# Second attention layer weighed with the probabilities stationary, its rows transposed one round later, output on two queues, router in two pieces

**Trace summary.** How to read it: one execution, slowest core, us unless ns; L and a number is a source line. 1 busy time by engine, 2 the same in 40 slices (tenths; PEclk the granted TensorE clock), 3 DMA queues, 4 the chain that set the end, 5 groups by cost and what they waited for, 6 DMA issues and landing times.

```text
span 183.9 us, 4757 instructions
## 1 busy us (share of the span) xinstructions
PE 166.2 (90%) x1766; PEld 123.4 (67%) x1766; DVE 156.2 (85%) x288; ACT 129.4 (70%) x237; POOL 93.4 (51%) x128
## 2 busy tenths in 40 slices
PE   7998998999979998999999999879999999999910
PEld 2755675566456666868788788657888888888800
DVE  4886999989997998699989998999969997766890
ACT  3548687677959795697898598277879788889000
POOL 6499967896988635799099749700003000000030
PEclk9999999999999999999999999978999999999995
DMA  4376341234131200022208400000291010000002
GB/s 113 105 194 150 96 145 27 47 118 138 33 101 47 71 4 4 4 82 72 74 26 290 152 0 0 0 0 4 75 336 50 0 57 4 0 0 0 2 0 57
DMA packets 16310, 12.29 MB, mean 67 GB/s; under 512 B 2920, under 2 KB 12944, under 8 KB 16288
## 3 DMA queue, kind: packets, MB, share of 16 engines
q1 hardware_dynamic: 14672, 11.28, 20.9%
q10 hardware_dynamic: 1616, 0.72, 1.4%
HBM read 10.91 MB, written 0.56 MB: 62 GB/s over the span
## 4 chain that ended last, share of the span: by engine, by line
PE 47%; DVE 20%; POOL 12%; ACT 10%; issue 7%; DMA 1%; DVEq 0%; ACTq 0%; POOLq 0%
PE probsT_ps L971 11%; DVE h_lo L1218 6%; PE scores_ps L765 4%; PE scores_ps L948 4%; PE scores_ps L950 4%; PE scores_ps L949 4%; PE probsT_ps L887 3%; POOL r_buf L1508 3%; PE dve_ps L971 3%; ACT probs L605 3%; POOL xn L1485 3%; ACT h_hi L597 2%; POOL w_lo L1497 2%; DVE probsT L1230 2%; POOL vals L1403 2%
## 5 line engine op out<-in xcount | busy, mean ns | idle before, releaser
L605 ACT ACTIVATE probs<-scores_ps,bias_cols 128x512 f32<-128x512 f32 x64 | 44.0, 694 | 13.7 <-PE scores_ps L950 11.6
L1218 DVE TENSOR_TENSOR h_lo<-probs,h_hi 128x512 fp32r<-128x512 f32 x64 | 44.6, 734 | 8.4 <-ACT h_hi L597 8.2
L597 ACT CAST h_hi<-probs 128x512 fp32r<-128x512 f32 x64 | 38.0, 623 | 0.0
L1525 POOL TENSOR_TENSOR rstd<-ve,neg_half 128x2 f32<-128x2 f32 (+1 forms) x3 | 2.8, 926 | 57.0 <-DVE ve L1257 57.0
L948 PE MATMUL scores_ps<-y2T_hi,w_hi 128*128 128x512 f32 (+1 forms) x66 | 26.0, 394 | 0.3 <-ACT probs L605 0.3
L949 PE MATMUL scores_ps<-y2T_lo,w_hi 128*128 128x512 f32 (+1 forms) x66 | 25.4, 385 | 0.0
L950 PE MATMUL scores_ps<-y2T_hi,w_lo 128*128 128x512 f32 (+1 forms) x66 | 25.4, 385 | 0.0
L971 PE MATMUL probsT_ps<-h_hi,w_hi 128*128 128x512 f32 (+1 forms) x48 | 19.1, 398 | 2.5 <-DVE h_lo L1218 2.5
L1103 DVE TENSOR_REDUCE top<-scores_ps 128x16 f32<-128x1024 f32 (+1 forms) x16 | 17.4, 1085 | 2.8 <-PE scores_ps L725 1.6
L971 PE MATMUL probsT_ps<-h_lo,w_hi 128*128 128x512 f32 (+1 forms) x48 | 18.7, 389 | 0.0
L971 PE MATMUL probsT_ps<-h_hi,w_lo 128*128 128x512 f32 (+1 forms) x48 | 18.4, 384 | 0.0
(11 more groups left out here) (174 smaller groups left out, 349.2 us busy)
## 6 DMA issues: line engine op xcount, KB each, us to landing
vals<-gates_dram SPq DMA_DIRECT2D x16, 256.0 KB, 5.2
raw_sb<-in_L_xattn_e_w SPq DMA_DIRECT2D x8, 256.0 KB, 3.0
x_sb<-in_L_xattn_e_w SPq DMA_DIRECT2D x8, 256.0 KB, 2.9
res<-in_x SPq DMA_DIRECT2D x8, 64.0 KB
ctx_sb<-in_ctx ACTq DMA_DIRECT2D x2, 256.0 KB, 5.7
spread<-keysT SPq DMA_DIRECT2D x32, 16.0 KB
out<-x_sb SPq DMA_DIRECT2D x8, 64.0 KB
x_sb<-in_x SPq DMA_DIRECT2D x1, 256.0 KB, 3.1
```

The lines of the kernel that those rows point to most:

```text
L597: nc.scalar.copy(h_hi[:, n % (2 * FC), :], h_raw[:, n % 4, :]).then_inc(h_hi_ready, 1)
L605: nc.scalar.activation(h_raw[:, n % 4, :], up_bank(n), ACT.Gelu, bias=bias_cols[:, i:i + 1]).then_inc(gelu_ready, 1)
L1218: nc.vector.tensor_tensor(h_lo[:, slot, :], h_raw[:, n % 4, :], h_hi[:, slot, :].bitcast(F32), ALU.subtract).then_inc(h_lo_ready, 1)
```

**Timings so far.**

| | before |
|---|---|
| time, median of 3 (lowest to highest) | 185.62 us (185.2 to 186.72) |
| profiled execution: time, span | 185.62 us, 183.9 us |
| TensorE (PE) busy | 166.2 us, 90% |
| VectorE (DVE) busy | 156.2 us, 85% |
| ScalarE (ACT) busy | 129.4 us, 70% |
| GpSimd (POOL) busy | 93.4 us, 51% |

**Task.**

```python
x = ln1(x + attn(x, x, x, causal=True))            # 16 heads of 8
x = ln2(x + attn(x, encoder_output, encoder_output))
x = ln3(x + moe(x))
def attn(q_in, k_in, v_in):
    scores = einsum('bqhd,bkhd->bhqk', Q, Kp) / sqrt(8)
    a = softmax(scores)
    o = einsum('bhqk,bkhd->bqhd', a, V).reshape(Bq, Sq, Dm)
    return o @ wo + bo
def moe(xf):                                         # 8 experts, FF 512, two chosen
    topw, topi = top_k(softmax(xf @ rw + rb), 2); topw = softmax(topw)
    combine = zeros((T, E)).at[arange(T)[:, None], topi].add(topw)
    h = gelu(einsum('td,edf->etf', xf, w1) + b1)
    eo = einsum('etf,efd->etd', h, w2) + b2
    return einsum('etd,te->td', eo, combine)
```

**Patch.** In the second layer the probabilities become the stationary operand and the values, with two columns of ones behind each pair of heads, the moving one. The result then has tokens on partitions; VectorE inverts 128x16 sums and multiplies by them, TensorE transposes the rows a round later and ScalarE copies them out before the projection, which writes the other half of its bank. GpSimd clears less of the values and writes the ones columns instead (not shown). In all even rounds the transposes of the normalized rows come after the next scores, and the query product after the transposes of the probabilities. Half of the output tiles are issued by ScalarE. The second half of the second chunk's router moves behind two remainders of the next step.

```diff
@@ -260,6 +263,12 @@
 
+        weighed_rows = dve_ps[:, 0:2 * HP * PW].rearrange("p (n v) -> p n v", v=PW)
+
+        def project_bank(p):
+
+            return dve_ps[:, 0:2 * D] if p < LPAIRS else dve_ps[:, 2 * D:4 * D]
+
         def projected(t):
...
@@ -427,8 +436,8 @@
                 sp.wait_ge(y_ready[p], 1)
-                for tile in range(i, i + n):
-                    sp.dma_start(out_half[tile // 2, tile % 2], y3[:, tile, :]).then_inc(stored, 16)
+                for tile in range(i, i + n, 2):
+                    sp.dma_start(out_half[tile // 2, 0], y3[:, tile, :]).then_inc(stored, 16)
             sp.wait_ge(stored, 16 * TILES)
...
@@ -499,6 +508,13 @@
                                          bias=col[f"b{n}"][:], scale=col[f"g{n}"][:]).then_inc(yT_ready, 1)
+
+            def mix_copy(t):
+                p = projected(t)
+                if p is not None and p >= LPAIRS:
+                    act.wait_ge(mixT_ready, p - LPAIRS + 1)
+                    act.wait_ge(proj_ready, p)
+                    nc.scalar.copy(mixedT[:].rearrange("p l t -> p (l t)"), dve_ps[:, 0:2 * P]).then_inc(mixT_copied, 1)
 
...
@@ -562,11 +578,18 @@
                     side_stage(t)
-                else:
+                elif t % 2 == 1:
                     side_stage(t)
                     queries(t)
-                if t % 2 == 0:
+                if t == 0:
                     probsT_copy(t)
+                    exponentials(t)
+                elif t % 2 == 0:
+                    mix_copy(t)
+                    yT_copy(t - 1)
+                    side_stage(t)
+                    probsT_copy(t)
+                    queries(t)
                     exponentials(t)
...
@@ -578,12 +601,12 @@
                     exponentials(t)
-                    yT_copy(t)
                     probsT_copy(t)
                 if t == 0:
                     load_context(0)
                     load_context(1)
                 w1_leading(t)
+            mix_copy(UNITS)
             probsT_copy(UNITS)
...
@@ -608,6 +631,7 @@
             gelu(0)
+            mix_copy(UNITS + 2)
             gelu(1)
...
@@ -628,6 +652,11 @@
                     router_exp(1, 1)
+
+            for p, (i, n) in enumerate(PARTS):
+                act.wait_ge(y_ready[p], 1)
+                for tile in range(i + 1, i + n, 2):
+                    act.dma_start(out_half[tile // 2, 1], y3[:, tile, :]).then_inc(stored, 16)
 
...
@@ -772,13 +801,24 @@
 
+            def mix_transpose(t):
+                p = projected(t)
+                if p is not None and p >= LPAIRS:
+                    pe.wait_ge(mixed_ready, p + 1)
+                    for l in range(2):
+                        mm = nc.tensor.transpose(dve_ps[:, l * P:(l + 1) * P], mixed[:, l, :], ident[:])
+                    mm.then_inc(mixT_ready, 1)
+
             def project(t):
                 p = projected(t)
                 if p is not None:
-                    pe.wait_ge(mixed_ready, p + 1)
+                    if p < LPAIRS:
+                        pe.wait_ge(mixed_ready, p + 1)
+                    else:
+                        pe.wait_ge(mixT_copied, p - LPAIRS + 1)
                     pe.wait_ge(w_in[p // LPAIRS, "o"], 16)
                     for l in range(2):
-                        mm = nc.tensor.matmul(dve_ps[:, l * D:(l + 1) * D], mixedT[:, l, :], wqkvo[p // LPAIRS, "o"][:],
+                        mm = nc.tensor.matmul(project_bank(p)[:, l * D:(l + 1) * D], mixedT[:, l, :], wqkvo[p // LPAIRS, "o"][:],
                                               start=True, stop=True)
...
@@ -841,20 +881,12 @@
                 else:
-                    for b in range(PB):
-                        t_ = slice(b * HK, (b + 1) * HK)
-                        for par in range(2):
-                            for g in range(GROUPS):
-                                hp = 2 * g + par
-                                first = hp * VW - par * 2 * HD
-                                nc.tensor.matmul(out_rows(g, b), flat(b)[:, first:first + VW], pairT[:, hp, :, t_],
-                                                 start=(par == 0), stop=(par == 1), skip_group_check=True)
-                    for par in range(2):
-                        for g in range(GROUPS):
-                            mm = nc.tensor.matmul(
-                                o[g * 32:(g + 1) * 32, 2 * P:4 * P].rearrange("p (l t) -> p l t", l=2),
-                                ones_win[:, 1 - par:3 - par, :].rearrange("p n v -> p (n v)"),
-                                pairT[:, 2 * g + par], start=(par == 0), stop=(par == 1), skip_group_check=True)
+                    for l in range(2):
+                        for hp in range(HP):
+                            for b in range(PB):
+                                t_ = slice(b * HK, (b + 1) * HK)
+                                mm = nc.tensor.matmul(weighed_rows[t_, l * HP + hp], pairT[:, hp, l, t_],
+                                                      vals[:, PB * q + b, hp, 0:PW], start=True, stop=True, skip_group_check=True)
                 mm.then_inc(pv_ready, 1)
...
@@ -908,6 +940,9 @@
                 scores(t)
+                mix_transpose(t)
+                if t % 2 == 0:
+                    xn_transpose(t - 1)
                 if t == 0:
...
@@ -922,15 +957,15 @@
                         logits(u)
-                if t > 0:
+                if t % 2 == 1:
                     queries(t)
                 probs_transpose(t)
+                if t % 2 == 0 and t > 0:
+                    queries(t)
                 project(t)
                 if t == OFFSET_ROUND:
                     await_side(pe, OPEN_V)
                     offset(1, dve_ps[:, 0:D])
-                if t < UNITS - 1:
-                    xn_transpose(t)
 
...
@@ -997,6 +1032,7 @@
             xn_transpose(UNITS - 1)
+            mix_transpose(UNITS)
             probs_transpose(UNITS)
...
@@ -1004,6 +1040,7 @@
             up_part(1, HALF, HALF)
+            mix_transpose(UNITS + 2)
             up(2)
...
@@ -1081,7 +1118,7 @@
                         dve.wait_ge(res_ready, q + 1)
-                    nc.vector.tensor_tensor(summed[:], dve_ps[:, 0:2 * D].rearrange("p (l d) -> p l d", l=2),
+                    nc.vector.tensor_tensor(summed[:], project_bank(p).rearrange("p (l d) -> p l d", l=2),
                                             res[:, n, 2 * q:2 * q + 2, :], ALU.add).then_inc(summed_ready, 1)
...
@@ -1127,6 +1164,16 @@
                     dve.wait_ge(pv_ready, p + 1)
+                    if p >= LPAIRS:
+                        nc.vector.reciprocal(share[:], weighed_rows[:, :, 2 * HD:PW]).then_inc(rsum_ready, 1)
+                        dve.wait_ge(rsum_ready, p + 1)
+                        if p > LPAIRS:
+                            dve.wait_ge(mixT_ready, p - LPAIRS)
+                        nc.vector.tensor_tensor(mixed[:].rearrange("p l (n j d) -> p (l n) j d", j=2, d=HD),
+                                                weighed_rows[:, :, 0:2 * HD].rearrange("p n (j d) -> p n j d", d=HD),
+                                                share[:].unsqueeze(3).broadcast_to((P, 2 * HP, 2, HD)),
+                                                ALU.mult).then_inc(mixed_ready, 1)
+                        return
                     o = dve_ps
...
@@ -1318,6 +1365,8 @@
                         rows_copy(0)
+                    if g == EXP1_STEP + 1 and n % FC == 1:
+                        router_second(1)
                     if g in (ROWS0_STEP, ROWS0_STEP + 1) and n % FC == 1:
...
@@ -1328,7 +1377,6 @@
                     router_first(1)
-                    router_second(1)
                 if g == EXP2_STEP:
```

More of the change, by code:

```diff
@@ L91, in build_decoder_layer @@
         keysT = sb("keysT", [P, 2, NSEQ, SEQ])
-        VW = 4 * HD
+        VW, PW = 4 * HD, 2 * HD + 2
         vals = sb("vals", [P, NSEQ, HP, VW])
-        ones_win = sb("ones_win", [P, 3, 2 * HD])
+        own_two = sb("own_two", [P, 2])
+        mixed = sb("mixed", [P, 2, D])
+        share = sb("share", [P, 2 * HP, 2])
         ones_four = sb("ones_four", [P, GH * HD])
@@ L204, in build_decoder_layer @@
         pv_ready, rsum_ready, mixed_ready = sem("pv_ready"), sem("rsum_ready"), sem("mixed_ready")
+        mixT_ready, mixT_copied = sem("mixT_ready"), sem("mixT_copied")
         proj_ready, summed_ready, stats_ready = sem("proj_ready"), sem("summed_ready"), sem("stats_ready")
@@ L305, in build_decoder_layer @@
         OFFSET_ROUND = 2
-        ROUTED = {14: (8,), 15: (9, 10, 11)}
+        ROUTED = {15: (8, 9, 10, 11)}
         VPART = NSEQ // 2
@@ L450, in side_read @@
                 elif what == "V":
-                    act.wait_ge(vals_cleared[part], 3)
+                    act.wait_ge(vals_cleared[part], 2)
                     for par in range(2):
@@ L813, in weigh @@
                 if p == 0:
-                    pe.wait_ge(ones_set, 8)
+                    pe.wait_ge(ones_set, 1 + GH)
```

(22 more changed lines are left out.)

**Predicted.** The prediction took VectorE, nearly full in the second attention layer, as the bound there, with ScalarE and TensorE binding soon after. Gains of 2.3 + 1.5 + 1.1 = 4.9 us gave 180.7 us, range 177.5 to 183.2.

**After the run.** Slower: a run takes 3.2% more time than it did.

The changed kernel takes 191.93 us (median of four runs, 191.21 to 192.05) against 185.94 us before in the same runs: ratio 1.0324, 95% interval 1.0283 to 1.0366. It is 6.0 us slower. The profiled execution spans 190.2 us against 183.9.

The account below looks back on a forecast made before the run.

Parts of the forecast that it names:

- the reordering puts it beside the next scores: Second attention layer: ScalarE's added mix copy, 0.57 us, falls beside the next scores; the normalized rows' wait moves behind those scores.
- Attention, 2.3 us forecast as gain: Second layer: VectorE relieved of 1.5 us a pair; of 6.2 us, 2.3 counted, as ScalarE and TensorE bind soon.
- 0.86 us a pair: Second layer: TensorE loses the ones products, 0.86 us a pair, for two row transposes costing about half of that.
- so little comes there: Tail: TensorE waits for the mix before its third up-product, so little gain; the sum has no term for it.
- a way to a slower end: ScalarE's new copy delays each second-layer exponential about 1 us, tail's wait the first GELUs 2 us: about 188 us; chance 0.05.
- The router in two pieces, 1.5 us forecast: Experts: two remainders go ahead of the second router's second half; 1.5 us back from the stall and twelve slow down-products.
- The output on two queues, 1.1 us forecast: End: four output issues take 2.31 us on one queue; with two each on two queues the last starts 1.1 us sooner.

**Why the prediction was wrong.**

**Main cause.** The forecast was 4.9 us faster; it became 6.0 us slower. The largest part is the order of the queries. In even rounds the change puts the query product behind the transposes of the probabilities, and ScalarE's query copy behind up to two copies of probabilities (1.09 us), while the next scores need that copy. This part alone, on the kernel before, took 189.42 us against 185.51, ratio 1.0194: 3.9 us. TensorE stood 4.1 us in seven waits ahead of the scores for the query copy; before it was 0.2 us. Putting the old order back into the changed kernel gave only 2.6 us (189.34), as two stands of TensorE for instructions grew from 1.1 to 2.9 us in sum and the granted clock fell to 0.50 for 3.4 us behind one of them.

**The step that failed: "the reordering puts it beside the next scores".** The prediction looked at what the new order does for the mix (the weighed rows of a pair) and for the normalized rows, and took it as free. It did not ask what the moved query copy feeds: the scores of the next round, on which VectorE's maximum waits. The delay was already 3.3 us before the second layer weighed anything, and the kernel before with late queries alone had the same delay there to 0.1 us. In place of no cost, the runs showed 3.9 us.

**Attention, 2.3 us forecast as gain.** The reciprocal became shorter as said (1.75 to 0.35 us where 0.2 was estimated; the size is 128x32, not the 128x16 that the prediction named). Little of it shows: with the old order of the rounds, the last mix transposed later and the weighing's operands in bf16, the second layer took 0.8 us less than before between the residuals of the fourth and the seventh pair of tiles (23.5 against 24.3 us), the bf16 products helping, and the whole was level with the kernel before (ratio 0.9999). TensorE there stands 4.4 us for GpSimd's normalized rows, 1.2 us before (its waits in that kernel, then before: us in total, times, longest):

```profile
PE act_ps L834 <- POOL xn L1536: 4.4, 5, 1.9
PE act_ps L797 <- POOL xn L1485: 1.2, 2, 0.9
```

The freed time of VectorE became a wait further down the path from mix to normalization. The prediction named ScalarE and TensorE as next to bind, and not this path. That the path takes up most of the gain is read from the waits; no run took it away alone.

**TensorE's products, "0.86 us a pair" lost.** The ones products went, but a weighing grew from 160 to 256 instructions, and TensorE then stood for instructions: 1.1 us in the changed kernel, 2.9 us with the old order put back, 3.2 us with the last mix transposed later as well. In this last kernel, moving all instructions by 160 places moved the stand to another weighing, and halving the weighing's instructions with bf16 operands removed it from the second layer: the time fell from ratio 1.0148 to 0.9999, of which the shorter bf16 products have a part that no run separates. The prediction counted durations of products and no instructions.

**The tail, "so little comes there".** The wait was seen, its price was not: the sum counts nothing for it. TensorE stood 1.9 us for the last mix, and then ran 3.3 us at a granted clock of 0.50 (1.2 GHz). Turning the last mix two up-products and one pair of transposes later gave 190.31 us in place of 191.93 (ratio 1.0253 in place of 1.0324). The prediction also named a way to a slower end, about 188 us, with a chance of 0.05. It had this wait right; its other half, ScalarE standing at the new copy in every pair, did not show in the rounds: ScalarE stood there once, 1.3 us, in the tail.

**The router in two pieces, 1.5 us forecast.** The mechanism is there, its size is not: from VectorE's entry to the gate transposes on TensorE it took 10.50 us before (114.64 to 125.14) and 10.09 us after (121.50 to 131.59), 0.4 us less. Before, TensorE stood 2.06 us, and from 121.9 to 125.3 its clock was granted at 0.50, which is what made the twelve products slow (0.63 us for eight of them, 0.39 at the full clock); after, the clock stayed at 1.00, but it stood three times, 0.63 and 0.92 us for remainders and 1.14 us for the gates, which now come later. The stand before:

```profile
120.81 0.47 PE L971 MATMUL probsT_ps<-h_hi,w_hi 128*128 128x512 f32 x1 [2.06 <-DVE h_lo L1218]
```

**The output on two queues, 1.1 us forecast.** From the first of the last issues to the end it took 5.4 us before (178.50 to 183.9) and 5.3 us after (184.90 to 190.2). The DMA view of the last 5.9 us, in 40 slices, before and after:

```profile
GB/s 0 0 0 0 0 0 0 0 0 0 0 24 42 80 83 87 83 83 94 87 83 87 83 76 69 80 87 76 59 59 90 90 83 66 24 0 0 0 0 0
```

```profile
GB/s 0 0 0 0 0 0 0 0 0 0 0 28 31 80 87 76 73 42 80 87 90 87 80 80 87 87 87 87 83 87 90 83 90 69 7 0 0 0 0 0
```

The bytes start at the same distance from the first issue and run at about 80 GB/s for 3.5 us in both. The four transfers were already back to back at that rate, so the fourth issue, 1.2 us earlier, only waited longer. The prediction took the last issue for the last link, and the row it read gives issues, not bytes.

**What to carry to other kernels.**

Before an operation is moved back in one engine's list, ask what it feeds: a 0.3 us copy behind two others cost 3.9 us because the next round's first products needed it. When many small matmuls replace fewer large ones, count instructions beside durations; a stand with no releaser in the middle of like matmuls is the sign, and shifting the instruction stream by a known number tells whether it is the instruction supply. An earlier DMA issue pays only if the bytes are not already back to back.

**What the runs showed of the hardware.**

TensorE's instructions came in packets of 16,384 bytes, one for about every 256 records, and three stands of 2.0, 1.2 and 2.81 us in two kernels lay at places that differ by multiples of 256, to one record. The Trainium skill, page "Runtime: NRT & Kernel Launch", section "Instruction fetch mechanics", says that instructions are refilled in blocks of 16 KiB, 256 instructions, the next block being fetched during the current one. The traces agree in size and count. The section also calls the cost of a block's boundary mostly hidden. At most of the boundaries no stand shows; at these three it was not hidden, and the measurement decides: 256 instructions of the weighing were used up in 1.26 us, while a packet alone took 0.93 to 1.30 us and TensorE went on 1.3 to 1.4 us after its end. What sets the time at which a packet starts, no run shows: in the kernel shifted by 160 instructions it began 0.5 us after TensorE had stopped.

TensorE's granted clock did not follow the length of a stand alone. It fell to 0.50 after a stand of 1.9 us in the changed kernel's tail, after one of 2.81 us in the shifted kernel's last weighing, after 2.06 us in the router before, and after 2.2 us in the second layer's rounds with the old order alone; but behind stands of 2.0 and 1.9 us in the same rounds (with old order and late last mix, in fp32 and in bf16) it stayed at 1.00.
